# Mixed order for the sums of squares and the scores of a cross-attention head

### What is the reference?

```python
def rmsnorm(x, w, eps=EPS):
    xf = x.astype(jnp.float32)
    var = jnp.mean(xf * xf, axis=-1, keepdims=True)
    return w * (xf * jax.lax.rsqrt(var + eps)).astype(x.dtype)
...
q = rmsnorm(q, q_norm_w)
k = jnp.repeat(k, n_rep, axis=1)
v = jnp.repeat(v, n_rep, axis=1)
k = rmsnorm(k, k_norm_w)
scale = 1.0 / np.sqrt(HEAD_DIM)
scores = jnp.einsum('bhqd,bhkd->bhqk', q, k) * scale + attention_mask
attn = jax.nn.softmax(scores.astype(jnp.float32), axis=-1).astype(q.dtype)
out = jnp.einsum('bhqk,bhkd->bhqd', attn, v)
```

### Which lines change?

The same eight matmuls, with the same operands and the same places in PSUM, are issued in another order: sums of squares and scores alternate. `n_mm` is still given by the fourth sum of squares and `sx_mm` by the last score.

```diff
-                for b in range(B):
-                    last = mm(ps[32 * b:32 * (b + 1), 3, 0:SEQ], ones[:], sq[:, j % 2, b * SEQ:(b + 1) * SEQ],
+
+                def norm(b):
+                    return mm(ps[32 * b:32 * (b + 1), 3, 0:SEQ], ones[:], sq[:, j % 2, b * SEQ:(b + 1) * SEQ],
                               start=True, stop=True)
-                last.then_inc(n_mm, 1)
-                for pair in range(2):
-                    for d in range(2):
-                        b = 2 * pair + d
-                        last = mm(ps[XS * d:XS * (d + 1), 2, pair * SEQ:(pair + 1) * SEQ],
-                                  keyc[:, b * XS:(b + 1) * XS], qT[:, j % 2, b * SEQ:(b + 1) * SEQ],
-                                  start=True, stop=True)
-                last.then_inc(sx_mm, 1)
+
+                def scores(b):
+                    pair, d = b // 2, b % 2
+                    return mm(ps[XS * d:XS * (d + 1), 2, pair * SEQ:(pair + 1) * SEQ],
+                              keyc[:, b * XS:(b + 1) * XS], qT[:, j % 2, b * SEQ:(b + 1) * SEQ],
+                              start=True, stop=True)
+
+                norm(0)
+                norm(1)
+                scores(1)
+                norm(2)
+                norm(3).then_inc(n_mm, 1)
+                scores(0)
+                scores(2)
+                scores(3).then_inc(sx_mm, 1)
```

### What does the profiler show before the change?

The page is one execution under the profiler, slowest core; times in us unless marked ns, Lnnn a source line. Parts: engine busy times, 40 slices in busy tenths (PEclk is TensorE's granted clock), DMA queues, the critical chain, the costliest instruction groups (busy, mean ns, idle before and its releaser), DMA issues.

```text
span 760.1 us, 12759 instructions
## 1 busy us (share of the span) xinstructions
PE 728.1 (96%) x4504; PEld 527.5 (69%) x4504; DVE 491.2 (65%) x828; ACT 423.7 (56%) x792; POOL 353.9 (47%) x339
## 2 busy tenths in 40 slices
PE   5899999999999999999999999999999999998996
PEld 3878874555555577767777777777777777776883
DVE  4897766867777566355747565566566654758737
ACT  2251115777777756555646566456554664765726
POOL 3631101543102344576574755756646657474602
PEclk9999997999999999999999999999999999999999
DMA  8504992064753014121120110111101101100002
GB/s 322 200 4 94 156 150 71 2 106 62 112 98 113 1 47 134 31 70 43 29 69 14 55 41 28 55 41 41 55 14 55 28 0 56 55 1 0 1 1 110
DMA packets 23154, 48.74 MB, mean 64 GB/s; under 512 B 4622, under 2 KB 5390, under 8 KB 22414
## 3 DMA queue, kind: packets, MB, share of 16 engines
q1 hardware_dynamic: 23114, 48.20, 25.6%
HBM read 33.02 MB, written 2.10 MB: 46 GB/s over the span
## 4 chain that ended last, share of the span: by engine, by line
PE 76%; DVE 10%; POOL 4%; ACT 3%; SPq 2%; DMA 2%; issue 2%; POOLq 0%; DVEq 0%; ACTq 0%
PE ps L1588 29%; PE ps L1882 9%; PE ps L1592 7%; PE ps L1871 6%; PE ps L1739 4%; PE ps L1829 4%; PE ps L1723 4%; PE ps L1693 3%; PE ps L1726 3%; PE ps L1696 2%; PE ps L1823 2%; SPq L300 2%; PE ps L2043 1%; POOL small L523 1%; DMA stk<-cpt 1%
## 5 line engine op out<-in xcount | busy, mean ns | idle before, releaser
L1588 PE MATMUL ps<-x1T,wqs 128*128 128x512 f32 x768 | 190.0, 396 | 1.4 <-DVE x1T L1268 1.4
L1588 PEld LDWEIGHTS ps<-x1T,wqs 128*128 128x128 f32 x768 | 140.5, 188 | 30.2 <-DVE x1T L1268 1.7
L833 ACT ACTIVATE sq<-ps 128x512 f32<-128x512 f32 x64 | 38.2, 597 | 97.4 <-PE ps L1588 97.2
L1214 DVE TENSOR_REDUCE small<-ps 128x4 f32<-128x1024 f32 x64 | 78.0, 1223 | 16.7 <-PE ps L1696 15.5
L712 ACT ACTIVATE pt<-ps 128x512 f32<-128x512 f32 x128 | 69.5, 595 | 33.4 <-PE ps L1726 32.6
L1588 PE MATMUL ps<-ws,xs 128*128 128x512 f32 x288 | 67.6, 392 | 1.6 <-POOL ws L406 0.8
L1588 PEld LDWEIGHTS ps<-ws,xs 128*128 128x128 f32 x288 | 53.5, 188 | 13.1 <-POOL ws L406 1.2
L523 POOL TENSOR_TENSOR small<-small,mhalf 128x8 f32<-128x8 f32 x32 | 52.5, 1642 | 15.3 <-DVE small L1312 15.3
L455 POOL COPY vst<-vx 128x128 f32<-128x128 f32 x32 | 9.3, 292 | 107.3 <-PE ps L1739 103.9
L529 POOL TENSOR_TENSOR prob<-prob,maskx 128x512 f32<-128x512 f32 x32 | 41.4, 1293 | 32.2 <-DVE prob L1318 32.2
L406 POOL TENSOR_TENSOR wqs<-wqraw,wqs 128x512 fp32r<-128x512 f32 x32 | 41.9, 1318 | 28.7 <-DVE wqs L1062 28.7
(11 more groups left out here) (187 smaller groups left out, 1458.0 us busy)
## 6 DMA issues: line engine op xcount, KB each, us to landing
stk<-cpt SPq DMA_DIRECT2D x96, 128.0 KB, 6.0
wqraw<-in_wqT SPq DMA_DIRECT2D x32, 256.0 KB, 2.6
wxraw<-in_woT SPq DMA_DIRECT2D x32, 256.0 KB, 2.6
wraw<-in_wqkv SPq DMA_DIRECT2D x3, 1024.0 KB, 11.8
kvraw<-in_wkT SPq DMA_DIRECT2D x2, 1024.0 KB, 6.8
kvraw<-in_wvT SPq DMA_DIRECT2D x2, 1024.0 KB, 10.7
xraw<-in_xT SPq DMA_DIRECT2D x8, 256.0 KB, 6.0
xres<-in_x SPq DMA_DIRECT2D x8, 256.0 KB, 2.6
```

What stands on the lines that cost most here:

```text
L833: nc.scalar.activation(sq[:, j % 2, sl], ps[:, nh, :], ACT.Square)
L1214: nc.vector.tensor_reduce(heads(top_of(i, c), 2), ps[:, 2 * c:2 * c + 2, :].rearrange("p r (j k) -> p r j k", j=2), AX.X, ALU.max).then_in ...
L1588: last = mm(dst, left(a, k), right(b, k), start=at_ == 0, stop=at_ == len(n) - 1)
```

### How long did it take before?

| what | value |
|---|---|
| time, median of 3 runs | 761.13 us (760.38 to 761.42) |
| the profiled execution: its own time, its span | 761.89 us, 760.1 us |
| TensorE matmuls (PE) busy | 728.1 us, 96% |
| TensorE weight loads (PEld) busy | 527.5 us, 69% |
| VectorE, ScalarE, GpSimd busy | 491.2 us, 423.7 us, 353.9 us |
| granted TensorE clock, mean | 0.991 |
| matmuls of the sums of squares (L1823) | 256 instructions, 20.4 us busy |
| matmuls of the scores (L1829) | 256 instructions, 34.7 us busy |

### Did it help?

The edit cost 4.4% of the run time.

The changed kernel took 794.22 us (median of 6 runs, 792.41 to 796.55) against 761.06 us (6 runs, 757.72 to 761.48): a ratio of 1.0444, 95% interval 1.0423 to 1.0465. It is slower by 33 us, or 4.4%. Runs of one kernel spread by some 4 us, with the granted clock: of the changed kernel three runs at 0.997 to 0.998 took 792.4 to 792.8 us, and three at 0.989 to 0.991 took 795.7 to 796.6 us. The profiled execution is one of the latter, 796.55 us with a span of 794.8 us. Against the profiled execution of before at the same mean clock, 0.991, its span is 34.7 us longer.

What follows compares the result with a forecast made beforehand. TensorE was taken to bound the kernel; 1.14 us more per head, 36.5 us for 32 heads, gave 797.6 us, trimmed to 797 us for thinner blocks that fill faster. Range 778 to 802 us.

Steps and rivals of the forecast that it cites:

- TensorE is the limit: Cross-attention stretch: TensorE busy 49.89 of 50 us, so whatever the eight matmuls lose or gain moves the end equally.
- hardly any: Of the 36.5 us added on TensorE over 32 heads, hardly any would be hidden by waits elsewhere.
- a third of their time free: In the cross-attention stretch, the engines other than TensorE were said to have a third of their time free.
- The step that the rows of before could not decide: In a head's block, a width change empties the whole array, also where columns are disjoint: 10 rounds, not 6; four blocks, not two.
- the other side: In a head's block, the array waits only for columns a matmul shares: 4 us gained, 757 us; chance a quarter, exact or half so.
- The sum: Per head, 10 x 0.22 + 4 x 0.13 = 2.72 us against 1.58; 1.14 us more, 36.5 us for 32 heads.
- The rival that forecast 757 us: Only shared columns wait: scores run beside norms, one 0.13 us gap a head goes, 4 us in all; chance a quarter.

### Why was the prediction right?

The main cause: the changed order changes the tile width three times inside a head where it changed once before. (The tile width is the number of columns of the weights: 32 for the four sums of squares of a head, here called norms, 64 for its four score matmuls, 128 for what comes before and after.) At each change the array runs empty, so that the eight matmuls form four blocks one after another (2.71 us) instead of two (1.58 us). With the same order and all eight matmuls made 32 columns wide, each score matmul split in two, the kernel took 757.8 us, against 794.2 us with the two widths.

- The forecast said that TensorE is the limit, so that a block's time passes to the end. That held. PE was busy for 49.89 of 50 us before and after, and the span grew by 34.7 us for 36.2 us of longer blocks. Of the difference 0.9 us was taken from a wait of PE for VectorE at the end of the first group (1.01 us before, 0.15 us after); the forecast had left this at "hardly any". Its "a third of their time free" for the other engines was about two fifths in that stretch (VectorE was busy for 30.0 of 50 us), which changes nothing.
- The step that the rows of before could not decide, whether a change of width also empties columns that it doesn't touch, went as forecast; the forecast had given the other side a quarter. In the changed kernel the score matmul of batch 1, on columns that the norms ahead of it leave free, has its weights loaded 0.55 us after the first load of these norms (412.87 against 412.32 us), as late as on shared columns. With all matmuls 32 columns wide the first scores started 0.01 us behind the norms. The Trainium skill, TensorEngine Tiling (Array Packing), Key Properties, says that changing the tiling mode, not just the tile, drains TensorE; this case's traces agree, for 128, 64 and 32 columns.
- The sum took 0.22 us for each round (matmul instructions that run side by side) and 0.13 us for the gap of each block: 10 rounds and four gaps, 2.72 us a head. It fits the 2.71 us of the trace. Its two prices were measured apart. With the four norms put between the two pairs of scores there is one more change and no pair is parted: 0.15 us a head in the trace, 0.17 us by the times (765.9 us against 760.6). With the four scores put between two and two norms there are as many changes as in that kernel, but the norms are parted: 0.40 us a head more in the trace, 0.44 us by the times (780.1 against 765.9 us), where the sum had 0.44. So of the 1.13 us a head some 0.26 to 0.30 us are two more gaps, and the rest, 0.83 to 0.87 us or about three quarters, is matmuls that ran side by side and now run one after another.
- The forecast time of 797 us was 2.8 us high against the median of 794.2 us. The absorbed wait is 0.9 us of this; most of the rest is the mix of runs. The forecast started from 761.13 us, a median of three runs of 760.4 to 761.4 us; runs of that length had a granted clock of 0.989 to 0.993 where it is on record. The changed kernel at 0.989 to 0.991 took 795.7 to 796.6 us, but half of its runs had 0.997 to 0.998 and took 792.4 to 792.8 us.
- The rival that forecast 757 us, only shared columns wait, is refuted by the second point for the kernel as changed. Its picture, norms and scores side by side, does come true once the widths are equal. That gave 757.8 us, but so did the old order at one width, 758.2 us: what brings it is the width, not the mixing.
- Also refuted: that norms and scores are kept apart because they write different PSUM banks or stream different operands. With both still differing and the widths made equal, nothing of the 33 us was left.

One thing stays open in part. At one width a head takes 1.43 us, 0.15 us less than before, which would be 4.9 us for 32 heads. The ratios of 0.9964 and 0.9973 are 2.7 and 2.1 us, with intervals that reach 4.2 and 3.7 us. The clock does not account for the shortfall. From the first weight load of the first head to that of the last, at a granted clock of 1.00, the trace of before has 367.56 us (306.86 to 674.42), and the two kernels of one width have 364.73 and 364.75 us (306.39 to 671.12 and 307.38 to 672.13). That is 2.8 us for 31 heads, where 0.15 us each would be 4.7 us. In both traces PE stands idle six times more in this stretch, for 0.9 us in all, ahead of output products, with nothing shown that it waits for; the wait for VectorE at the end of the first group is 0.1 us longer; and the query products are busy for some 0.4 us more (182.1 and 182.2 us against 181.7). About 0.4 us is left, and why these three appear is not shown.

### What carries over to other kernels?

Order matmuls of different tile widths by width, not by the columns they use. Each change of width cost about 0.15 us here, and four float32 matmuls of 256 streamed columns that it parted into two and two cost 0.40 to 0.44 us more. Where two kinds of small matmuls follow each other, one width for both can pay even at twice the instructions: here their order was then free and the gap between them went away, for a gain of only 0.3% (757.8 and 758.2 us against 760.6). To see it in a profile, look at the idle time of the weight loads ahead of a block whose width, the second number of a shape such as 128*32, differs from that of the block before: 0.35 to 0.41 us, mostly put down to "issue", with PE busy, went with a change of width here. The gap alone is no proof: ahead of transposes that followed products of the same 128 columns the loads were idle for 0.52 us in the same trace of before.

### What did the runs show of the hardware?

At one width weight loads run ahead even on columns that are streaming: the loads of the scores began 0.25 us after the first load of the sums of squares, against 0.57 us with two widths. Sixteen 32-column score instructions took 0.86 us, less than eight 64-column ones (1.01 us), as no change of width stood between them and the sums of squares; a round of four 32-column instructions took as long as one of two 64-column ones, 0.22 us. The gap depends little on the direction of the change: the load path was idle for 0.41 us from 32 columns to 64 or 128, 0.38 to 0.39 us from 64 to 32 or 128, and 0.35 us from 128 to 32 or 64.

The times of one kernel go with its granted clock. Of 25 runs of the kernel before, six at 0.997 to 0.998 took 757.7 to 757.9 us, two at 0.987 took 762.3 and 762.5 us, and the others lie between: a spread as large as one gap a head costs. Of the 40 slices of the clock row of the changed kernel's profiled execution only the seventh, in the self-attention, ahead of the change, and the last are below nine tenths:

```profile
PEclk9999998999999999999999999999999999999998
```

In the profile of before the seventh slice holds a stretch, 120 to 128 us, with a granted clock of 0.50, which is the lower level of 1.2 GHz; PE was busy for all of it, and for 3.98 of the 5 us ahead of it, in which the clock fell (0.86 on average).
